# Four-part wave of a mixture-of-depths block: the order of the parts within a step, and the place of roots, exponentials and gather operands

### Which function is being tuned?

```python
def _L1_ffn_ref(x, attention_mask, position_ids, router_w, router_b, wq, wk, wv, wo, w1, w2, ln1, ln2):
    ...
    weights = (x @ router_w)[..., 0] + router_b[0]
    k = int(CAP * s)                      # 16
    topv, topi = jax.lax.top_k(weights, k)
    thr = topv[:, -1]
    sel_mask = (weights > thr[:, None]).astype(x.dtype)
    kc = k - 1
    sel_idx = jnp.sort(topi[:, :kc], axis=1)
    x_sel = x[bidx, sel_idx]
    ...
    hn = rmsnorm(x_sel, ln1)
    q = rope(heads(hn @ wq), pos_sel)
    kk = rope(heads(hn @ wk), pos_sel)
    v = heads(hn @ wv)
    sc = jnp.einsum('bhqd,bhkd->bhqk', q, kk) / np.sqrt(hd).astype(np.float32)
    sc = sc + m_sel[:, None]
    a = jax.nn.softmax(sc, axis=-1)
    o = jnp.einsum('bhqk,bhkd->bhqd', a, v).transpose(0, 2, 1, 3).reshape(b, kc, d) @ wo
    x1 = x_sel + o
    x2 = x1 + jax.nn.gelu(rmsnorm(x1, ln2) @ w1) @ w2
    proc = x2 * w_sel[..., None]
    out = jnp.zeros_like(x).at[bidx, sel_idx].set(proc)
    return out + x * (1.0 - sel_mask)[..., None]
# at the end of the layer
    x = _layernorm(x + _L1_ffn_ref(x, ...), axis=-1)
```

### What does the change do?

The parts of a step are taken in reverse on every engine: the youngest part, at the earliest stage, first. The roots of both norms, the exponentials and the sums that follow them move from a second or third pass over the step to their part's own turn, so that what follows on the same engine in that step comes behind them. The copies of one-hot columns that the gathers read (`operands`) are made for all four parts before the first step. For parts 1 to 3 the third of the four spreadings of values is made after `centre` of the part before it.

```diff
--- before.py
+++ after.py
@@ -1916,7 +1916,7 @@
 
         def at_stage(t):
 
-            return [(p, t - p) for p in range(PARTS) if 0 <= t - p < STAGES]
+            return [(p, t - p) for p in reversed(range(PARTS)) if 0 <= t - p < STAGES]
 
         @block.sync
         def _(sp):
@@ -2164,11 +2164,14 @@
             counted = 0
             operands(0)
             kept()
+            for p in range(1, PARTS):
+                operands(p)
             for t in range(STAGES + PARTS - 1):
                 for p, at in at_stage(t):
                     if at == 0:
                         select(p)
                         mean(p, xs_sb, ms_sb)
+                        scale_rows(p, xsel, std_sb, rs_sb, hn_sb)
                     if at == 2:
                         rotate(p)
                     if at == 3:
@@ -2178,12 +2181,19 @@
                     if at == 4:
                         done(dve, v1_ps, p)
                         own_values(p, 1, 0).then_inc(v1_sb, 1)
-                        done(dve, v2_ps, p)
-                        own_values(p, 2, 1).then_inc(v2_sb, 1)
+                        if p == 0:
+                            done(dve, v2_ps, p)
+                            own_values(p, 2, 1).then_inc(v2_sb, 1)
                     if at == 5:
                         centre(p)
+                        if p + 1 < PARTS:
+                            done(dve, v2_ps, p + 1)
+                            own_values(p + 1, 2, 1).then_inc(v2_sb, 1)
+                        sums(p)
                     if at == 8:
                         attended_rows(p)
+                        mean(p, sq2_sb, ms2_sb)
+                        scale_rows(p, x1, std2_sb, rs2_sb, hn2_sb)
                     if at == 11:
                         final_rows(p)
                     if at == 12:
@@ -2193,20 +2203,9 @@
                     if at == 14:
                         shift(p)
                 for p, at in at_stage(t):
-                    if at == 0:
-                        scale_rows(p, xsel, std_sb, rs_sb, hn_sb)
-                        if p + 1 < PARTS:
-                            operands(p + 1)
                     if at == 4:
                         done(dve, v3_ps, p)
                         own_values(p, 3, 0).then_inc(v3_sb, 1)
-                    if at == 5:
-                        sums(p)
-                    if at == 8:
-                        mean(p, sq2_sb, ms2_sb)
-                for p, at in at_stage(t):
-                    if at == 8:
-                        scale_rows(p, x1, std2_sb, rs2_sb, hn2_sb)
                     if at == 12:
                         statistics(p, 0, ra_sb)
                         counted += OB // 2
@@ -2294,30 +2293,27 @@
                             for half in range(2):
                                 act.wait_ge(mt_ps, half + 1)
                                 copy(MT[:, 4 * half:4 * half + 4].rearrange("p g r -> p (g r)"), ps[:, 3, half, :]).then_inc(mt_sb, 1)
+                        root(p, ms_sb, std_sb)
                     if at == 1:
                         turned(p, 0, "ln1", ht_ps, ht_sb)
                     if at == 2:
                         copy_values(p)
                     if at == 3:
                         queries_keys(p)
+                    if at == 5:
+                        exps(p)
                     if at == 6:
                         turned_p(p)
                     if at == 7:
                         attended_cols(p)
                     if at == 8:
                         squares(p)
+                        root(p, ms2_sb, std2_sb)
                     if at == 9:
                         turned(p, 1, "ln2", ht2_ps, ht2_sb)
                     if at == 10:
                         gelu(p)
                 for p, at in at_stage(t):
-                    if at == 0:
-                        root(p, ms_sb, std_sb)
-                    if at == 5:
-                        exps(p)
-                for p, at in at_stage(t):
-                    if at == 8:
-                        root(p, ms2_sb, std2_sb)
                     if at == 13:
                         final_root(p)
                     if at == 14:
```

### What did one profiled run look like?

The page is one execution under the profiler, slowest core; times in us unless marked ns, Lnnn a source line. Parts: engine busy times, 40 slices in busy tenths (PEclk is TensorE's granted clock), DMA queues, the critical chain, the costliest instruction groups (busy, mean ns, idle before and its releaser), DMA issues. The chain is left out here.

```text
span 2091.0 us, 53208 instructions
## 1 busy us (share of the span) xinstructions
PE 1914.6 (92%) x17959; PEld 1357.9 (65%) x17959; DVE 1374.2 (66%) x3130; ACT 1127.4 (54%) x2454; POOL 814.6 (39%) x809
## 2 busy tenths in 40 slices
PE   7999879999979999999997999998999999997575
PEld 6999746666644444444444775447888888887464
DVE  4777769999834545545545993436777777777546
ACT  4777568888833333333334652334656556564326
POOL 1212168888813333333333440003444444443140
PEclk9999879999979999999998998999999999999777
DMA  4521211211115112112010004763232322321102
GB/s 177 155 40 30 46 42 54 57 54 52 50 42 170 71 52 81 49 73 81 40 81 1 0 2 198 304 276 93 80 88 76 87 79 84 88 75 51 52 2 81
DMA packets 132801, 167.97 MB, mean 80 GB/s; under 512 B 7545, under 2 KB 121465, under 8 KB 122873
## 3 DMA queue, kind: packets, MB, share of 16 engines
q1 hardware_dynamic: 132004, 166.51, 24.4%
q10 hardware_dynamic: 720, 0.46, 0.1%
HBM read 117.90 MB, written 48.79 MB: 80 GB/s over the span
## 5 line engine op out<-in xcount | busy, mean ns | idle before, releaser
L882 POOL TENSOR_TENSOR c_gu<-c_tb,c_sg 128x512 f32<-128x512 f32 x128 | 162.1, 1266 | 331.7 <-PE c_ps_y L927 164.7
L1518 POOL TENSOR_TENSOR e_pn<-e_p,e_rc 128x1232 f32<-128x1232 f32 x64 | 219.4, 3428 | 179.0 <-DVE e_rc L1751 179.0
L1016 ACT ACTIVATE c_sg<-c_ps_a 128x512 f32<-128x512 f32 x160 | 95.6, 597 | 239.1 <-PE c_ps_b L912 238.9
L1603 PE MATMUL e_ps<-e_vo,EW 128*128 128x128 f32 x1280 | 173.8, 275 | 2.9 <-ACT EW L1671 2.9
L1572 PE MATMUL e_ps<-cT,e_g 128*128 (+1 forms) x1024 | 166.8, 296 | 5.2 <-ACT EW L1658 5.2
L1671 ACT ACTIVATE EW<-e_ps 128x512 f32<-128x512 f32 (+1 forms) x192 | 99.9, 523 | 124.3 <-PE e_ps L1592 124.3
L911 PE MATMUL c_ps_a<-c_h,w_c_w 128*128 128x512 f32 x320 | 166.9, 603 | 0.0
L912 PE MATMUL c_ps_b<-c_h,w_c_w 128*128 128x512 f32 x320 | 164.3, 595 | 0.0
L927 PE MATMUL c_ps_y<-c_gu,w_c_w 128*128 128x512 f32 x320 | 163.3, 592 | 0.5 <-POOL c_gu L882 0.5
L1603 PEld LDWEIGHTS e_ps<-e_vo,EW 128*128 128x128 f32 x1280 | 158.9, 192 | 3.8 <-issue 3.8
L1559 PE MATMUL e_ps<-EW,e_xT 128*128 128x308 f32 x512 | 149.5, 433 | 12.4 <-ACT EW L1658 12.4
(11 more groups left out here) (375 smaller groups left out, 4463.6 us busy)
## 6 DMA issues: line engine op xcount, KB each, us to landing
e_vo<-vo_dram SPq DMA_DIRECT2D x64, 640.0 KB, 4.5
vo_dram<-e_vb SPq DMA_DIRECT2D x38, 1024.0 KB, 3.8
c_cb<-cb_dram SPq DMA_DIRECT2D x32, 1024.0 KB, 5.5
b_vb<-ctxb_dram SPq DMA_DIRECT2D x64, 208.0 KB, 2.4
XT<-xT_dram SPq DMA_DIRECT2D x1, 3584.0 KB, 12.2
a_xa<-x_dram SPq DMA_DIRECT2D x1, 3584.0 KB, 21.6
sums_dram<-a_xa SPq DMA_DIRECT2D x14, 256.0 KB, 3.6
X<-sums_dram SPq DMA_DIRECT2D x7, 512.0 KB
```

Of the source, the lines that this page charges most:

```text
L882: nc.gpsimd.tensor_tensor(gu[:, i % GR, :], tb[:, i % 2, :], sg[:, q, :], ALU.mult).then_inc(gp_sb, 1)
L1518: nc.gpsimd.tensor_tensor(pn[:, s % 2, 0:SC, :], p[:, s % 2].rearrange("p h k -> p k h"), rc[:, s % 2].unsqueeze(1).to_broadcast([S, SC, H ...
L1603: last = nc.tensor.matmul(ps_y[:, 0:D], pT[:, s % 2, j, :], vo[:, s, j, :], start=j == 0, stop=j == PC - 1)
```

### How fast was the old version?

| | |
|---|---|
| measured, median of 3 | 2090.7 us (2089.86 to 2097.2) |
| the profiled execution | 2092.98 us, its span 2091.0 us |
| mean granted TensorE clock | 0.952 |
| PE busy | 1914.6 us, 92% |
| DVE busy | 1374.2 us, 66% |
| ACT busy | 1127.4 us, 54% |
| POOL busy | 814.6 us, 39% |
| first gather of the last block (L2341) | at 1949.81 us |
| first added rows (L2134) | at 2049.88 us |
| last final scaling on ScalarE (L2286) | from 2081.68 us |

### What was expected?

In the mixture of depths no engine was taken as full; waits between engines and a fallen clock set its length. Terms -12 - 1.5 + 3 + 3 = -7.5 us gave 2083 us, range 2074 to 2091.

### Faster or slower?

The kernel needs nearly the same time, 0.15% less.

The changed kernel takes 2088.09 us, median of 20 (2084.19 to 2093.91), against 2091.43 us for the kernel before, median of 20 (2087.18 to 2097.2): ratio 0.9985, 95% interval 0.9978 to 0.9992, so 3.3 us or 0.15% faster.

A forecast was written before the change was run, and what follows sets the result against it.

The forecast's parts named there:

- the score steps: Mixture of depths, around the scores: independent work of the youngest part fills TensorE's waits, 40 us shrinking to 27 or 28, -12 us at best.
- switches of ScalarE's table: Mixture of depths, ScalarE: fewer table switches among root and gelu give 1 or 2 us, entered as -1.5 us.
- the clock: Score stretch of the mixture of depths: the clock falls again for part of it, +3 us.
- the end: Last scalings and stores: ScalarE's next root delays the first scaling, four scalings run back to back, +3 us.
- The rival: Roots and exponentials block ScalarE and VectorE each step, score stretch keeps its length, stores bunch: 2095 us; no separate chance given.

### Why was the prediction wrong: the direction held, the gain was less than half?

The prediction was 7.5 us faster, within 2074 to 2091 us; measured are 3.3 us, 2088.1 us against 2091.4. In the two profiles, counted from the first gather of the block, it is 142.7 to 140.3 us, 2.4 us. Its sum had four terms: -12 us for the score steps, -1.5 for switches of ScalarE's table, +3 for the clock, and +3 for the end. The first three make -10.5 us; up to TensorE's last matmul 8.7 us were gained (124.3 to 115.6 us). From there to the end 6.3 us were lost again.

**The main cause.** The whole change takes 8.2 us of idle time off TensorE (27.4 to 19.2 us, up to its last matmul), and the reversed order in the last steps gives 6.3 us back behind that matmul, where scalings and stores are left. That stretch in the profiles of eight kernels:

| order of the parts in the last steps | kernels | last matmul to end, us |
|---|---|---|
| oldest first on every engine | the kernel before; the changed kernel with the old order in all steps; the changed kernel with the old order in the last six steps | 18.4, 18.4, 18.4 |
| oldest first, youngest first in ScalarE's last pass alone | the kernel before with that one pass turned round | 21.7 |
| youngest first, oldest first in ScalarE's last pass alone | the changed kernel with that one pass turned back | 21.9 |
| youngest first on every engine | the changed kernel; the kernel before with the order reversed and nothing else; the same with the gather operands made early | 24.7, 24.7, 24.6 |

With the old order restored in the last six steps alone, and all else as changed, the block takes 134.7 us instead of 140.3 and the kernel 2082.5 us, ratio 0.9963 instead of 0.9985. So what the end gave back is the order's doing, and can be had again.

**The end, forecast +3 us, measured +6.3: the step that failed.** Its mechanism was right as far as it went. ScalarE does run the root of the next part ahead of the scaling of a part, the first scaling started 4.3 us after its shift was there, and the scalings ran back to back. This pass alone is worth 3.3 us (turned round in the kernel before) or 2.8 us (turned back in the changed one), so 3 us was a fair price for it. The Trainium skill, TensorE: Matmul & The Clock Gate, section Architectural detail, calls ScalarE and VectorE strict first-in-first-out; the trace agrees, with the scaling behind the root from 2052.1 to 2056.4 us. But the sum had one engine's queue only. VectorE's pass is turned round as well: its own scaling of part 2, 2.1 us, stands between its last constants and the shift that the last scaling needs, where it stood ahead of those constants before. And the stores, which had gaps before, left back to back near 290 GB/s and ended 8.4 us after the last scaling instead of 6.1. With ScalarE's pass turned back the stretch was still 3.5 us longer than before, and the old order on all engines took that away. How it divides among the passes of VectorE, GpSimd and TensorE no run shows. VectorE's pass and the stores had both been in sight, in the diff and in the timeline.

**The score steps, forecast -12 us: the number came out by luck.** The scores of the last part were done after 64.8 us instead of 77.3, 12.5 us sooner. But from the first scores to the last TensorE was idle only 2.1 us less (6.3 to 4.2). Most of the rest is work that the new order puts ahead of the first scores or behind the last ones (110 matmuls other than scores in between instead of 204), and it had to be done there. I counted the whole shrinking of that stretch as time saved and put nothing against it in the stretch behind. I also read 10.5 us of waits for normalised rows as waits of the score steps; 4.8 of them lay ahead and 5.7 behind. What holds is the idea that independent work fills the waits: the 8.7 us up to the last matmul are nearly all idle time. It takes the order and the other edits together. The order alone makes the kernel 20 us slower (2112.2 us), since each gather then stands right behind the building of its operands; TensorE waited 8.4 us for them in three steps. Operands made ahead remove that (first scores at 37.4 us instead of 56.7, last matmul at 121.7 instead of 139.9). The moved roots, exponentials and sums remove 8.1 us of waits behind the scores (last matmul at 115.6, ratio 1.0018 to 0.9985). Without the order these edits leave the kernel where it was (2091.3 us, ratio 0.9997, last matmul at 123.1).

**Table switches, forecast -1.5 us, and the clock, forecast +3 us.** The switches did fall from 9 to 7, at 1.28 us each, but what they were worth in the block no run shows by itself. The clock did fall, and more of it behind the score steps than in them. The granted clock stood at its lower level, 1.2 GHz, for 30.7 us on end, of which 18.9 lie between the last scores and the first added rows and were full of matmuls. If such time counts half at 2.4 GHz, 9.5 us go on the clock there, against 3.7 before; attention of a part took 3.60 us at the lower level and 2.04 at the upper one, so this is an upper estimate. That stretch, which the sum did not have at all, grew by 4.4 us, from 24.3 to 28.7: some 5.8 us more for the clock and 4.1 for work that now comes ahead of the first added rows (a third attention, a third first layer of the network), less 5.6 us of idle time that went away. Over the block up to the last matmul TensorE's busy time stayed as it was (96.9 and 96.4 us) at a mean granted clock of 0.82 and 0.78, so a net loss by the clock does not show there. That the clock would have stayed up with another schedule is not shown: no run held it up.

**The rival, 2095 us by ScalarE and VectorE blocking each other in every step while the score stretch keeps its length, did not come about:** TensorE's idle time between the first and the last scores fell (6.3 to 4.2 us). The bunched stores that it also named did come about.

**How firm this is.** The times of the kernels are medians, but every place within the block is read from one profile of each kernel. The stretch behind the last matmul agrees within 0.1 us among kernels with the same order there. Places ahead of it move by 1 to 3 us with where the clock falls, in code that is the same. The kernel with ScalarE's pass turned back, ratio 0.9972, is not told apart from the changed one by its times (0.9961 to 0.9984 against 0.9978 to 0.9992); the one with the old order in the last six steps is (0.9951 to 0.9975).

### What carries over to other kernels?

In a skewed pipeline, youngest-first helped where TensorE waited for the other engines inside a step, and hurt where the oldest part headed for a tail of scalings and stores: there the oldest part should go first. Choose the order by step, not once for all; here that took the ratio from 0.9985 to 0.9963. When an order is reversed, list for every engine what now stands directly ahead of what the end needs, the stores too, and price each; and see whether anything produced at the end of a step is now wanted at the head of the next. Measure the gain at a mark that has the same work ahead of it in both orders, such as TensorE's last matmul: the last scores said 12.5 us, the last matmul 8.7.

### What did the runs show of the hardware?

The granted clock stayed at 0.50 from 2009.0 to 2027.8 us while TensorE's records show it busy throughout, with attention matmuls of 16 columns for most of that time (64 of them in 3.6 us; 2.04 us in the kernel before when the clock was up). It had fallen at about 1997 us, behind a wait of 1.71 us. The Trainium skill, TensorE: Matmul & The Clock Gate, Part 1: The HAM clock gate, says that the throttled state is the default and that activity releases it. Here TensorE was busy for 29.5 of the 30.7 us at 0.50 before the clock rose, so the trace does not agree that activity as these records show it is enough; why the clock stayed down no run here shows. All the kernels with the reversed order in the score steps had such a stretch, 23.9 us or longer, from one of their last scores on; the three with the oldest part first there had none over 10.2 us between their first scores and their first added rows.

A switch of ScalarE's table cost 1.28 us and nothing visible beside it: in the changed kernel the load starts at 2029.95 us and the root behind it at 2031.25.

```profile
2029.52 0.42 ACT L2269 ACTIVATE mod_sq<-mod_x 128x256 f32<-128x256 f32 x1
2029.95 1.28 ACT L2236 ACT_TABLE_LOAD   x1
...
2031.25 0.30 ACT L2236 ACTIVATE mod_std<-mod_ms,mod_floor 128x2 f32<-128x2 f32 x1
```
